# LayerNorm-2 scaling on GpSimd, and other vector work put elsewhere in a batch, in an adaLN transformer block with routed experts

### What is the reference?

```python
mod = (silu(c) @ wmod).reshape(4, 6, 1, 256)
sa, ca, ga, sb, cb, gb = (mod[:, i] for i in range(6))
ga, gb = (sign(g) * maximum(abs(g), 0.25) for g in (ga, gb))

h = layernorm(x) * (1 + ca) + sa            # statistics over 256
q, k, v = split(h @ W, 3)                   # W [256, 768]
s = triu(q @ k.T / sqrt(256))
x = x + ga * (softmax(where(s == 0, -9e15, s)) @ v)

h = layernorm(x) * (1 + cb) + sb            # layernorm 2
p = softmax(h @ router)                     # 8 experts
w, e = top_k(p, 2);  w = softmax(w)
y = sum over the two: w * (silu(h @ gate[e]) * (h @ up[e])) @ down[e]   # F = 512
x = x + gb * y
```

### Which lines change?

The scaling of the layernorm-2 rows goes from VectorE to GpSimd, which does it ahead of its two modulation passes and one step earlier in its own order; the semaphores between the two engines for it go away. `ln_stats(b + 1)` moves from step 3 of the loop to the head, ahead of `mask(b, 0)`. `route_slots` moves from step 4 of the next batch to the head of the one after it, behind `residual` (in the last batch to step 5). The two choices are made in steps 2 and 3 and not both in step 2, and the ranks that follow from them in step 4. GpSimd then sends all eight tiles of the first choice behind the last modulation of a batch, where it sent four ahead of it; in the last batch the eight go in steps 6 and 7 and not in 5, 6 and 7.

```diff
-LAST_SEND = {5: range(0, 2), 6: range(2, 5), 7: range(5, 8)}
+LAST_SEND = {6: range(0, 4), 7: range(4, 8)}
...
@@ GpSimd
             def inverse_deviation(b, pos):
                 pool.wait_ge(veps2_made, nth(b, NT, pos))
-                pool.tensor_tensor(rstd2[:, pos:pos + 1], veps2[:, pos:pos + 1],
-                                   minus_half[:, 0:1], ALU.pow).then_inc(rstd2_made, 1)
+                passed()
+                link(pool.tensor_tensor(rstd2[:, pos:pos + 1], veps2[:, pos:pos + 1], minus_half[:, 0:1], ALU.pow))
             def modulate_h2(b, pos):
-                pool.wait_ge(xn2_made, nth(b, NT, pos))
+                pool.wait_ge(x1_stored[pos % 2], b * (8 * NT) + 16 * (pos // 2 + 1) + 16)
                 passed()
-                link(pool.tensor_tensor(h2[:, ORDER[pos], :], h2[:, ORDER[pos], :], mod_row(b, 2), ALU.mult))
-                pool.tensor_tensor(h2[:, ORDER[pos], :], h2[:, ORDER[pos], :], mod_row(b, 1), ALU.add
-                                   ).then_inc(h2_made, 1)
+                row = h2[:, ORDER[pos], :]
+                link(pool.tensor_scalar(row, row, mv2[:, pos, 0:1], rstd2[:, pos:pos + 1], ALU.subtract, ALU.mult))
+                link(pool.tensor_tensor(row, row, mod_row(b, 2), ALU.mult))
+                pool.tensor_tensor(row, row, mod_row(b, 1), ALU.add).then_inc(h2_made, 1)
...
                 if not first:
-                    if b >= 2:
-                        send_rows(b - 2, 0, range(0, 4))
-                    modulate_h2(b - 1, NT - 2)
                     inverse_deviation(b - 1, NT - 1)
                     modulate_h2(b - 1, NT - 1)
                     if b >= 2:
-                        send_rows(b - 2, 0, range(4, NT))
+                        send_rows(b - 2, 0, range(NT))
                         send_rows(b - 2, 1, range(NT))
                         all_sent(b - 2)
...
-                    if k >= 3:
-                        modulate_h2(b, k - 3)
+                    if k >= 2:
+                        modulate_h2(b, k - 2)
                     inverse_deviation(b, k - 1)
-                    if k == 4 and not last:
+                    if k == 1 and not last:
                         pool.wait_ge(veps_made, nth(b + 1, 1, 0))
...
-                modulate_h2(b, NT - 3)
+                modulate_h2(b, NT - 2)
                 if last:
-                    modulate_h2(b, NT - 2)
                     inverse_deviation(b, NT - 1)
...
@@ ScalarE (TensorE's ranks(b - 1, b, last) likewise from k == 3 to k == 4)
-                    if k == 3 and not first:
+                    if k == 4 and not first:
                         ranks_out(b, last)
-                    if k in (1, 3) and not first:
-                        route_exp(b - 1, k // 2)
+                    if k in (1, 4) and not first:
+                        route_exp(b - 1, k // 4)
...
@@ VectorE
-            def scaled(b, pos):
-                dve.wait_ge(rstd2_made, nth(b, NT, pos))
-                dve.wait_ge(x1_stored[pos % 2], b * (8 * NT) + 16 * (pos // 2 + 1) + 16)
-                dve.tensor_scalar(h2[:, ORDER[pos], :], h2[:, ORDER[pos], :], mv2[:, pos, 0:1], rstd2[:, pos:pos + 1],
-                                  ALU.subtract, ALU.mult).then_inc(xn2_made, 1)
...
                 if not first:
-                    scaled(b - 1, NT - 2)
                     residual(b - 1, NT - 1)
+                if b >= 2:
+                    route_slots(b - 2, b - 1)
                 dve.wait_ge(sc_full[1], nth(b, SC_USES, 2))
                 dve.tensor_copy(qT[:, 1, :], sc[1][:, :]).then_inc(sc_free[1], 1)
-                if not first:
-                    scaled(b - 1, NT - 1)
+                if not last:
+                    ln_stats(b + 1)
                 mask(b, 0)
...
-                    if k >= 3:
-                        scaled(b, k - 3)
                     residual(b, k - 1)
                     normaliser(b, k)
-                    if k == 2 and not first:
-                        for c in range(2):
-                            route_choice(b - 1, c)
-                    if k == 3 and not last:
-                        ln_stats(b + 1)
-                    if k == 4 and not first:
+                    if k in (2, 3) and not first:
+                        route_choice(b - 1, k - 2)
+                    if k == 4 and last:
+                        low_part(2)
+                    if k == 5 and last:
                         route_slots(b - 1, b)
-                        if last:
-                            low_part(2)
-                    if k == 5 and last:
+                    if k == 6 and last:
                         first_tiles(0)
-                    if k == 6 and last:
+                    if k == 7 and last:
                         first_tiles(1)
-                    if k == 7 and last:
-                        low_part(3)
-                scaled(b, NT - 3)
...
-            scaled(B - 1, NT - 2)
             residual(B - 1, NT - 1)
-            scaled(B - 1, NT - 1)
+            low_part(3)
             low_part(4)
```

More of the change, by code:

```diff
@@ L104, in main_uses @@
             misc.append(("pm", k))
-        if k == 3:
+        if k == 4:
             misc.append("rank")
@@ L293, in build @@
         x1_made, x1_stored = sem("x1_made"), [sem(f"x1_stored{n}") for n in range(2)]
-        veps2_made, rstd2_made = sem("veps2_made"), sem("rstd2_made")
-        xn2_made, h2_made = sem("xn2_made"), sem("h2_made")
+        veps2_made = sem("veps2_made")
+        h2_made = sem("h2_made")
         h2_rows_made = sem("h2_rows_made")
```

### Where does the old version spend its time?

One profiled execution on the slowest core, in us unless ns is written; L12 is line 12 of the kernel. 1 busy time (PEld: TensorE's weight loads), 2 busy tenths in 40 slices (PEclk: granted clock), 3 DMA queues, 4 the chain that ended last, 5 costly groups with the idle time before them and its releaser, 6 DMA issues.

```text
span 718.2 us, 11692 instructions
## 1 busy us (share of the span) xinstructions
PE 639.2 (89%) x3104; PEld 497.6 (69%) x3105; DVE 362.4 (50%) x953; ACT 210.4 (29%) x478; POOL 374.6 (52%) x504
## 2 busy tenths in 40 slices
PE   6799999799979988525999999999999999999993
PEld 3376667467656655414888888888888888888882
DVE  3467737955795589684544333333333334343331
ACT  2133634353345344442112112121212121221210
POOL 3204411375346625887676665555555555555553
PEclk9999999999999999756999999999999999999997
DMA  5229961032112211213455455444444444444433
GB/s 190 77 93 317 359 204 30 30 108 99 61 45 74 75 45 53 81 55 93 113 126 89 83 88 74 80 73 80 74 81 71 82 70 81 71 75 79 75 57 37
DMA packets 53529, 67.28 MB, mean 94 GB/s; under 512 B 8588, under 2 KB 44308, under 8 KB 53368
## 3 DMA queue, kind: packets, MB, share of 16 engines
q0 software_dynamic: 16704, 27.11, 21.8%
q1 hardware_dynamic: 36792, 39.76, 18.0%
HBM read 43.65 MB, written 23.21 MB: 93 GB/s over the span
## 4 chain that ended last, share of the span: by engine, by line
PE 64%; DVE 15%; POOL 9%; issue 6%; DMA 3%; ACT 2%; POOLq 0%; DVEq 0%; SPq 0%; ACTq 0%
PE sc L1527 27%; PE po L1547 8%; PE pmisc L1547 8%; POOL rows_hbm L515 5%; PE tp L1538 4%; PE sc L1415 4%; PE po L1353 3%; PE sc L1338 3%; PE tp L1514 2%; DVE work L920 2%; DVE stats L856 2%; PE tp L1366 1%; DMA rows_hbm<-h_rows,slot_i 1%; DMA out_dram<-y_sb,place_i 1%; DVE h L943 1%
## 5 line engine op out<-in xcount | busy, mean ns | idle before, releaser
L1527 PE MATMUL sc<-high,hinT 128*128 x568 | 198.4, 410 | 0.6 <-POOL low L542 0.6
L618 POOL DMA_INDIRECT out_dram<-y_sb,place_i x71 | 113.7, 1602 | 94.5 <-DVE y_sb L1209 66.0
L1198 DVE TENSOR_TENSOR fused<-act_sb,sc 128x512 f32<-128x512 f32 x71 | 48.8, 688 | 157.6 <-ACT act_sb L813 157.6
L813 ACT ACTIVATE act_sb<-sc 128x512 f32<-128x512 f32 x71 | 42.4, 598 | 289.7 <-PE sc L1527 289.7
L1527 PEld LDWEIGHTS sc<-high,hinT 128*128 128x128 f32 x568 | 108.2, 191 | 24.9 <-issue 1.0
L1527 PE MATMUL sc<-low,hinT 128*128 x284 | 113.4, 399 | 0.0
L606 POOL DMA_INDIRECT gb_rows<-gb_hbm,place_i x71 | 72.7, 1024 | 59.7 <-POOL place_i L601 56.0
L1353 PE MATMUL po<-work 128*128 128x256 f32 x288 | 71.9, 397 | 16.1 <-DVE h L943 15.7
L1353 PEld LDWEIGHTS po<-work 128*128 128x128 f32 x288 | 54.6, 195 | 31.8 <-DVE h L943 23.8
L515 POOL DMA_INDIRECT rows_hbm<-h_rows,slot_i x64 | 65.3, 1020 | 19.3 <-issue 16.3
L1338 PE MATMUL sc<-work 128*128 128x512 f32 (+3 forms) x192 | 68.1, 492 | 1.5 <-DVE work L981 1.5
(11 more groups left out here) (211 smaller groups left out, 931.8 us busy)
## 6 DMA issues: line engine op xcount, KB each, us to landing
hin<-rows_hbm SPq DMA_DIRECT2D x71, 129.5 KB, 2.1
work<-in_L_attn_x_dram SPq DMA_DIRECT2D x4, 1024.0 KB, 8.4
xr<-in_L_attn_x_dram SPq DMA_DIRECT2D x32, 128.0 KB, 2.4
out_dram<-h SPq DMA_DIRECT2D x32, 128.0 KB, 1.7
raw<-n_kernel_gating_EDF_dram SPq DMA_DIRECT2D x8, 512.0 KB, 5.0
raw<-L_ffn_kernel_up_EDF_dram SPq DMA_DIRECT2D x8, 512.0 KB, 5.9
down_sb<-ffn_kernel_down_EFD_dram SPq DMA_DIRECT2D x8, 512.0 KB, 7.0
work<-in_L_wmod_dram SPq DMA_DIRECT2D x1, 1536.0 KB, 10.2
```

The source lines that it names most:

```text
L618: pool.indirect_dma_start(out=out_rows, out_offset=bass.IndirectOffsetOnAxis(ap=place_i[:, n, 0:1], axis=0), in_=y_sb[:, n, :], in_offset= ...
L813: act.activation(act_sb[:, par, :], sc[0][:, par * F:(par + 1) * F], ACT.Silu).then_inc(act_made, 1)
L1198: dve.tensor_tensor(fused[:, par, :], act_sb[:, par, :], sc[1][:, par * F:(par + 1) * F], ALU.mult).then_inc(fused_made, 1)
L1527: mm = pe.matmul(sc[w][:, par * F:(par + 1) * F], hinT[:, par, x_low, c * P:(c + 1) * P], rhs, start=(c == 0 and not x_low and not w_low), ...
```

### What were the times without the change?

| quantity | before |
|---|---|
| time, median of 3 (lowest, highest) | 722.47 us (721.43, 723.08) |
| the profiled execution's own time / its span | 719.97 us / 718.2 us |
| TensorE matmul busy | 639.2 us (89%) |
| VectorE busy | 362.4 us (50%) |
| ScalarE busy | 210.4 us (29%) |
| GpSimd busy | 374.6 us (52%) |
| chain that ended last, by engine | PE 64%, DVE 15%, POOL 9%, issue 6% |

### What was expected?

VectorE was taken to set the middle of each batch's attention loop, with TensorE and ScalarE next. Gains of 14 us less a 7 us cost in batch 0 gave -7 us, 715.5 us, between 709 and 722.5 us.

### Did it help?

Change in run time: +0.33%.

| quantity | before | changed |
|---|---|---|
| time, median of 13 runs each (lowest, highest) | 721.38 us (718.94, 723.08) | 723.52 us (719.3, 726.83) |
| ratio, 95% interval | | 1.0033 [1.0018, 1.0048] |
| span of the profiled execution | 718.2 us | 720.7 us |
| VectorE / GpSimd busy | 362.4 / 374.6 us | 357.4 / 412.5 us |
| chain that ended last, by engine | PE 64%, DVE 15%, POOL 9%, DMA 3% | PE 60%, DVE 11%, POOL 11%, DMA 9% |

The change made the kernel slower by 0.33%, about 2.4 us. VectorE's share of the chain fell from 15% to 11%, as the change meant it to; GpSimd's rose from 9% to 11% and the DMA's from 3% to 9%.

The account below looks back on a forecast made before the run.

Parts of the forecast that it names:

- A cost of 7 us at the head of batch 0: Head of batch 0: x of batch 1 lands at 42.3 us, first mask 7.7 us late, TensorE slack perhaps 1 us.
- A gain of 3.5 us in batch 0's loop: Batch 0's loop: about 4.5 us of VectorE work taken out, 3.5 us counted as gained before TensorE and ScalarE limit.
- Gains of 5 and 4.5 us in batches 1 and 2: Loops of batches 1 and 2: about 7.5 us of VectorE work taken out, 5 and 4.5 us counted as gained.
- 1 us won in batch 3, and GpSimd's extra passes and later sends free: Last batch: 1.5 us off VectorE's loop, 1 us counted; GpSimd's eight extra passes and later sends taken as nought.
- The way to the slower side: TensorE takes over early, loops give only 6 us, batch 0 loses 7, GpSimd's final chain grows 2: 725.5 us; slower 0.16.

### Why was the prediction wrong?

The forecast was 7 us faster, to 715.5 us; the measured outcome is 0.33% slower. **The main cause is the head of batch 0.** The change puts the layernorm statistics of the next x ahead of the first mask there, and VectorE executes in program order. The next x landed at 41.9 us, VectorE stood idle for 9.4 us, the mask moved from 37.3 to 45.4 us, TensorE ran dry behind it (no matmul between 45 and 50 us), and batch 1 began 8.0 us later. With that load issued at 20 us in place of 32 us and nothing else altered the kernel took 715.9 us, ratio to the kernel before 0.9929 [0.9907, 0.9952], against 1.0033 for the change: 7.5 us. With the statistics put back into the loop in batch 0 alone it took 717.6 us, ratio 0.9948.

Point by point:

- *A cost of 7 us at the head of batch 0, from a load that lands too late.* Right in mechanism, and near in size: the marks show 8.0 us and the early load gives back 7.5 us.
- *A gain of 3.5 us in batch 0's loop to set against it.* **Wrong, and the step that failed first.** (The forecast counted gains of 5, 4.5, 3.5 and 1 us without naming the batches; they are read here in the order of its sentence ahead of them, batches 1 and 2, then 0, then 3.) The forecast took VectorE's work to set that loop. From the first mask to batch 1 it took 50.1 us before and 50.0 us changed, so nothing came of the gain; behind the first residual alone it was 1.2 us (34.4 to 33.2 us). With the head's wait gone that last stretch took 33.5 us with the statistics put back into the loop and 33.3 us with them hidden at the head, and batch 1 began at 87.6 and 87.8 us, where it had begun at 87.4 us before. Two other limits stood close behind VectorE. The first is the transfers: SyncE's queue, above all the loads of the expert weights, kept the DMA engines 95.4% busy between 53 and 87 us already in the kernel before, the residuals' rows of x wait behind the weights, and VectorE's wait for them rose from 1.7 to 8.3 us. The second is TensorE: with the weights loaded a batch later that queue's share was 17.6% and the waits for those rows were gone, and the stretch still took 31.8 us, with VectorE waiting for TensorE's products.
- *Gains of 5 and 4.5 us in batches 1 and 2.* About right in batch 2, 4.4 us. Of these 3.1 us are the statistics' move, since with the statistics back in the loop everywhere batch 2 took 67.9 us and with them at the head 64.7 us. Batch 1 gained 3.9 us in the changed kernel's profile, but with the same code for batch 1 the other profiles have it at 64.3 to 67.4 us, a gain of 0.8 to 3.9 us; what makes the difference is open.
- *1 us won in batch 3, and GpSimd's extra passes and later sends free.* **Wrong: the last batch grew by 3.0 us.** Up to the sixth tile it is 1.7 us faster, but behind that GpSimd itself sets the end, and its piece up to the last low part grew from 39.6 to 44.3 us. With the scaling of the last batch back on VectorE it took 41.1 us and the kernel 720.9 us, ratio 0.9999 [0.998, 1.0018], where the change had 1.0033 [1.0018, 1.0048]; the intervals just meet. With the early load of x in both, the same edit took the kernel from 715.9 to 711.6 us, ratios 0.9929 and 0.9869, whose intervals are apart. A scaling that cost VectorE 0.44 us on average cost GpSimd 1.24 us; three of them stand in that piece, and with them GpSimd's last three low parts met VectorE's and took 9.06 us, against 6.93 us with the scaling back. The other 1.5 us are not shown: the sends that the change placed later put two more of them, about 1.3 us each, into the piece, which would be enough, but they were not moved alone.
- *The sum.* The marks give +8.0 - 3.9 - 4.4 + 3.0 - 0.2 = 2.5 us, the difference of the spans (720.7 less 718.2). The forecast for the same stretches is 7 - 3.5 = +3.5 us up to batch 1, -9.5 us in batches 1 and 2, and -1 us in batch 3. The first is missed by 4.5 us, the next two by 1.2 us together and the last by 4.0 us; the experts' -0.2 us taken off, these make the 9.5 us between -7 and +2.5. The way to the slower side was named (TensorE takes over, batch 0 loses, GpSimd's chain grows by 2 us) and slower had a chance of 0.16; the transfers as a limit in batch 0 were not named.

With both costs taken away, by the early load and by VectorE's scaling in the last batch, the kernel took 711.6 us, ratio 0.9869 [0.985, 0.9887]: the idea was sound and paid in the middle batches; two ends of the program made it a loss.

### What carries over to other kernels?

Work moved to an idle stretch of an in-order engine must have its input there by then, in the first iteration too, where loads are issued late behind set-up; when it hasn't, moving the load earlier is worth trying ahead of moving the work back (here 0.9929 against 0.9948, with intervals that overlap). A share taken off the engine that sets a loop is worth only the distance to the next limit, so look at who waits how long for the other engines and queues in that same stretch, batch by batch, and at how full the DMA engines are in it. Work handed to a slower engine should be priced where that engine is itself the last one.

### What did the runs show of the hardware?

- GpSimd took 1.24 us on average for the row scaling, a tensor-scalar on 128x256 float32 with two per-partition operands, and VectorE 0.44 us; GpSimd's two-input passes over the same tile took only 0.73 us on average.
- Low parts (128x1024, two SBUF inputs) on GpSimd and VectorE at once slow both. VectorE's last five in the kernel before, which GpSimd's low parts met only at their end, and in the changed kernel, where they ran side by side with GpSimd's three of 9.06 us from 323.25 us on:

```profile
317.03 5.76 DVE L961 TENSOR_TENSOR low<-raw,high 128x1024 fp32r<-128x1024 f32 x5
```

```profile
320.05 10.06 DVE L951 TENSOR_TENSOR low<-raw,high 128x1024 fp32r<-128x1024 f32 x5
```

  The Trainium skill, page "SBUF — State Buffer", says in the part on the ports that a VectorE operation with two SBUF inputs and a GpSimd operation that reads SBUF take a shared port in turns, the loser blocked for the whole instruction. The trace agrees: 5.76 us against 10.06 us for the same five. Where the two sets did not meet, with the scaling of the last batch back on VectorE, they took 5.76 and 6.93 us (317.90 to 323.66 us, and 324.66 to 331.59 us), 12.7 us together, and side by side 12.3 us from the first start to the last end, so little was gained by running them at once.
- TensorE's granted clock, 1.00 while it was busy 9.97 of 10 us, was 0.58 in the stretch in which it was busy 4.21 of 10 us and 0.86 in the next 7 us, between the levels of 1.2 and 2.4 GHz. The first residual slipped by 9.3 us where the mask had slipped by 8.1 us; what the clock cost in this is not measured apart. In the profile of the kernel with the last batch's scaling put back, which has the same program up to there, the clock was 1.00 from 55 to 62 us, and the first residual came 15.4 us after the mask, against 16.9 us in the changed kernel with 0.86.
